# Mamba-2 block with FFN on eight cores: 128-row decay products, skip term by ScalarE, B and C by kind of product, fillers, a new call order, folded squares

### What does this kernel compute?

```python
# u: 16 x 256 x 256; D_INNER 512, D_STATE 128, 8 heads of 64, CHUNK 32
x = u + mamba2(layernorm(u));  x = x + ffn(layernorm(x))
# mamba2
zxbcdt = einsum("bld,ed->ble", u, W_in)                 # z 512, xBC 768, dt 8
xBC = silu(conv4(xBC) + conv_b);  x, B, C = split(xBC)
dt = softplus(dt_raw + dt_bias);  A = -exp(A_log);  A_cs = cumsum(dt * A)
y[l] = sum_{s<=l} (C[l].B[s]) exp(A_cs[l]-A_cs[s]) dt[s] x[s] + D * x[l]
yg = y * silu(z)
out = (yg * rsqrt(mean(yg*yg) + eps) * rms_w) @ W_out.T
# ffn: both weights rounded to MXFP4 in blocks of 32, then
x = gelu(x @ w_up + up_bias) @ w_down + down_bias
```

### What does the change do?

- Decays: the operand `cs_s` gets a copy per sequence with zeros in the other sequence's rows, so that its products contract over 128 rows and not 64, and the mask is a product in fp32r and not bf16. GpSimd spreads the sums over the heads in four halves.
- The skip term: ScalarE writes D times x into the PSUM bank (`seed`, four instructions a chunk), and the matmuls accumulate on it; 16 matmuls go.
- B and C: the products are called by kind, high by high first, each kind as soon as its operands are there.
- Fillers: `stay_warm` matmuls between the input transposes and after dt (18 in place of 15), and five `fill_in` of two each.
- The squares: GpSimd adds the halves of the 512 squares, and TensorE sums two tiles, not four.
- The row constants come by a broadcast DMA and not by a matmul; the identity is made ahead of the other masks.
- VectorE gives the low parts of w_x and the clamp of the weight rounding to GpSimd, the rounding of w_B and w_C and -A to ScalarE; two of its steps of the rounding of each weight become one.
- New orders of the calls on all engines.

```diff
@@ TensorE, decays
-                pe.wait_ge(cs_in, 3)
-                pe.wait_ge(cs_spread, j + 1)
+                pe.wait_ge(cs_in, 3 + 2 * s)
                 for half, ps in enumerate(ps_seg[b]):
-                    last = pe.matmul(ps[:, :], cs_s[r, tok(i if i == j else SEQ_TILES)],
-                                     cs_heads[r, j, half * 512:half * 512 + 512], start=True, stop=i != j)
+                    pe.wait_ge(cs_spread, 2 * j + half + 1)
+                    last = pe.matmul(ps[:, :], cs_s[:, s, tok(i if i == j else SEQ_TILES)],
+                                     cs_heads[:, j, half * 512:half * 512 + 512], start=True, stop=i != j)
                     if i == j:
-                        last = pe.matmul(ps[:, :].rearrange("p (h q) -> p h q", q=P), ident_b[:, :],
-                                         never_b[:, :].unsqueeze(1).broadcast_to([P, HEADS // 2, P]), start=False, stop=True)
+                        last = pe.matmul(ps[:, :].rearrange("p (h q) -> p h q", q=P), ident_r[:, :],
+                                         never_r[:, :].unsqueeze(1).broadcast_to([P, HEADS // 2, P]), start=False, stop=True)
@@ skip term
-                for m in range(KI):
-                    pe.matmul(ps_y[c % 2][:, tok(m)], diag_d[:, m, :], xbc[:, X_TILE + m, tok(c)], start=(m == 0), stop=False)
+            def seed(c):
+                if c == 0:
+                    act.wait_ge(silu, XT)
+                    act.wait_ge(zs, KI)
+                if c >= 2:
+                    act.wait_ge(yg_ok, c - 1)
+                for m in range(KI):
+                    last = act.activation(ps_y[c % 2][:, tok(m)], xbc[:, X_TILE + m, tok(c)], ACT.Copy, scale=d_skip[:, m:m + 1])
+                last.then_inc(seeded, 1)
@@ squares
+            def fold_squares(c):
+                pool.wait_ge(sq, c + 1)
+                half = D_INNER // 2
+                pool.tensor_tensor(ysq[:, 0:half], ysq[:, 0:half], ysq[:, half:], ALU.add).then_inc(folded, 1)
...
-                pe.wait_ge(sq, c + 1)
-                for k in range(KI):
-                    last = pe.matmul(ps_ssq, ysq[:, tok(k)], tri[:, P - 1:P], start=(k == 0), stop=(k == KI - 1))
+                pe.wait_ge(folded, c + 1)
+                for k in range(2):
+                    last = pe.matmul(ps_ssq, ysq[:, tok(k)], tri[:, P - 1:P], start=(k == 0), stop=(k == 1))
@@ B and C
+            def in_bc(s, part):
+                if part == 0:
+                    pe.wait_ge(wbchi, 1)
+                    pe.wait_ge(xnhi, s + 1)
+                elif part == 1:
+                    pe.wait_ge(xnlo, s + 1)
+                else:
+                    pe.wait_ge(wbclo, 1)
+                a, b = ((0, 0), (0, 1), (1, 0))[part]
@@ fillers
+            def fill_in():
+                pe.wait_ge(dts, 2)
+                stay_warm(2, ps_t0)
@@ TensorE order up to the second chunk
             turn_tile(0, 3, ps_xn, xnT)
-            stay_warm(4)
-            in_bc(0)
-            in_bc(1)
+            in_bc(0, 0)
+            in_bc(0, 1)
+            in_bc(1, 0)
+            in_bc(0, 2)
+            in_bc(1, 1)
+            in_bc(1, 2)
             in_dt(0)
+            stay_warm(1)
+            stay_warm(1)
             in_dt(1)
             in_x(2)
+            fill_in()
             in_x(3)
             in_x(4)
             in_x(5)
+            fill_in()
+            fill_in()
+            in_z(0)
             running_sums()
-            in_z(0)
+            fill_in()
             in_z(1)
             in_z(2)
             in_z(3)
+            fill_in()
+            chunk_turn(0)
+            chunk_decay(0)
             chunk_cb(0)
-            chunk_decay(0)
             chunk_decay(1)
-            chunk_turn(0)
-            skip(1)
-            skip(0)
+            chunk_decay(2)
             chunk_turn(1)
-            chunk_decay(2)
             chunk_y(0)
@@ GpSimd
             rstd_norm(0, 0)
             rstd_norm(0, 1)
+            low_bc()
+            low_x(0)
+            low_x(1)
             split_z(0)
-            split_z(1)
-            diagonal()
             dt_plus_one()
             dt_lost()
             dt_end()
-            spread_cs(0)
-            spread_cs(1)
+            split_z(1)
+            scale_out()
+            spread_cs(0, 0)
+            spread_cs(0, 1)
+            spread_cs(1, 0)
+            spread_cs(1, 1)
             chunk_in(1)
-            scale_out()
-            rstd_gated(0)
+            fold_squares(0)
             chunk_in(2)
+            rstd_gated(0)
+            clamp(0)
+            fold_squares(1)
@@ weight rounding on VectorE
-            def q_clamp(w):
-                dve.tensor_scalar(q_c[w][:, :], q_c[w][:, :], FP4_TOP, -FP4_TOP, ALU.min, ALU.max).then_inc(q_step[w], 1)
-            def q_up(w):
-                dve.tensor_scalar(bits, bits, HALF_STEP, None, ALU.add).then_inc(q_step[w], 1)
-            def q_cut(w):
-                dve.tensor_scalar(bits, bits, STEPS, None, ALU.bitwise_and).then_inc(q_step[w], 1)
+            def q_step_down(w):
+                dve.tensor_scalar(bits, bits, ON_FP4, ON_FP4, ALU.add, ALU.subtract).then_inc(q_step[w], 1)
```

More of the change, by code:

```diff
@@ L76 @@
 Q_SCALES = Q_AMAX + 3
-Q_UNIT, Q_CLAMP, Q_UP, Q_CUT, Q_DONE = (Q_SCALES + i for i in range(1, 6))
+Q_UNIT, Q_CLAMP, Q_STEP, Q_DONE = (Q_SCALES + i for i in range(1, 5))
 E_BC = HEADS + 2 * D_STATE
 N_ROWS = 2 * HEADS + D
[L82 to L89, removed]
 def block_of(b):
     return b // len(BLOCKS), *BLOCKS[b % len(BLOCKS)]
-def pooled(b):
-    s, i, j = block_of(b)
-    return s in POOLED and i != j
 def heads(ap):
@@ L152, in mamba_ffn_layer @@
         row_keep, row_low, row_s, row_l, row_one = (params[:, i:i + 1] for i in range(params.shape[1] - 5, params.shape[1]))
-        row_in = sb("row_in", [1, N_ROWS])
         spread = sb("spread", [P, N_ROWS])
-        dtb = spread[:, 0:HEADS]
+        dtb, a_log = spread[:, 0:HEADS], spread[:, HEADS:2 * HEADS]
         dnb = spread[:, 2 * HEADS:]
@@ L333, in _ @@
             sp.dma_start(params[:, :], columns).then_inc(ld_params, 16)
+            sp.dma_start(spread[:, :], rows.unsqueeze(0).broadcast_to([P, N_ROWS])).then_inc(ld_rows, 16)
             sp.dma_start(wz[:, :, :], w_z.rearrange("(k p) e -> p k e", p=P)).then_inc(ld_wz, 16)
@@ L352, in rstd_norm, with spread_cs @@
                                    ALU.pow).then_inc(rs[n], 1)
[L354 to L358, removed]
-                                   ALU.mult).then_inc(cs_spread, 1)
[L361 to L365, removed]
+            def spread_cs(i, half):
+                pool.wait_ge(cs_in, 1)
+                n = HEADS // 2
+                at = cs_heads[:, i, half * n * P:(half + 1) * n * P].rearrange("p (h q) -> p h q", h=n)
+                pool.tensor_tensor(at, row_head[:, half * n:(half + 1) * n].unsqueeze(2).broadcast_to([P, n, P]),
+                                   cs_l[:, tok(i)].unsqueeze(1).broadcast_to([P, n, P]),
+                                   ALU.mult).then_inc(cs_spread, 1)
             def chunk_in(c):
@@ L430, in _, with low_bc @@
[L430 to L437, removed]
+            def low_bc():
+                pool.wait_ge(wbchi, 1)
+                low(pool, wx_p[:, 1, :, 0:E_BC], wx[:, :, 0:E_BC], wx_p[:, 0, :, 0:E_BC]).then_inc(wbclo, 1)
@@ L438, in _, with low_x, clamp @@
+            def low_x(k):
+                pool.wait_ge(wxhi, k + 1)
+                low(pool, wx_p[:, 1, k, E_BC:], wx[:, k, E_BC:], wx_p[:, 0, k, E_BC:]).then_inc(wxlo, 1)
+            def clamp(w):
+                pool.wait_ge(q_step[w], Q_UNIT)
+                pool.tensor_scalar(q_c[w][:, :], q_c[w][:, :], FP4_TOP, -FP4_TOP, ALU.min, ALU.max).then_inc(q_step[w], 1)
+            pool.memset(ident[:, :], 0.0).then_inc(const_step, 1)
+            pool.wait_ge(const_step, 1)
             pool.affine_select(out=ident[:, :], in_=ident[:, :], compare_op=ALU.not_equal, fill=1.0, base=0,
@@ L439, in _ @@
                                pattern=[[-1, P]], channel_multiplier=1).then_inc(const_step, 1)
+            pool.memset(eps[:, :], EPS).then_inc(const_step, 1)
+            pool.memset(minus_half[:, :], -0.5).then_inc(const_step, 1)
+            pool.memset(never[:, :], NEVER).then_inc(const_step, 1)
+            pool.memset(tri[:, :], 1.0).then_inc(const_step, 1)
+            pool.memset(after[:, :], 1.0).then_inc(const_step, 1)
+            pool.memset(one[:, :], 1.0).then_inc(const_step, 1)
@@ L440, in _ @@
+            pool.memset(dA_rows[:, :, :], 0.0).then_inc(const_step, 1)
+            pool.wait_ge(const_step, 9)
             pool.affine_select(out=tri[:, :], in_=tri[:, :], compare_op=ALU.is_ge, fill=0.0, base=0,
                                pattern=[[1, P]], channel_multiplier=-1).then_inc(const_step, 1)
-            for below in (never, after):
+            for below in (after, never):
                 pool.affine_select(out=below[:, :], in_=below[:, :], compare_op=ALU.is_gt, fill=0.0, base=0,
@@ L463, in _ @@
```

(74 more changed lines are left out.)

260 lines of the change are left out of this document (98 added, 162 removed).

### Where does the old version spend its time?

How to read it: one execution, slowest core, us unless ns; L and a number is a source line. 1 busy time by engine, 2 the same in 40 slices (tenths; PEclk the granted TensorE clock), 3 DMA queues, 4 the chain that set the end, 5 groups by cost and what they waited for, 6 DMA issues and landing times.

```text
span 82.6 us, 1487 instructions; the slowest of 8 cores (80.3 to 82.6 us)
## 1 busy us (share of the span) xinstructions
PE 76.1 (92%) x548; PEld 65.1 (79%) x548; DVE 64.4 (78%) x127; ACT 43.6 (53%) x79; POOL 34.5 (42%) x56
## 2 busy tenths in 40 slices
PE   0899999999999989999999999999999969999950
PEld 0886999988777855957697886999899939999940
DVE  0276689899999996997949997979789888997030
ACT  6000291529996499559910701645595789945000
POOL 5435029954204940067009104279106705925400
PEclk9999999999999999999999999999999999999999
DMA  0989999970000000000000000000000000000303
GB/s 0 222 154 270 312 315 325 317 256 15 0 0 0 0 0 0 4 0 0 0 8 0 0 0 0 4 12 0 0 0 0 0 0 8 0 0 0 127 0 127
DMA packets 2905, 5.11 MB, mean 62 GB/s; under 512 B 337, under 2 KB 2130, under 8 KB 2642
## 3 DMA queue, kind: packets, MB, share of 16 engines
q1 hardware_dynamic: 2898, 5.02, 20.8%
HBM read 4.50 MB, written 0.52 MB: 61 GB/s over the span
## 4 chain that ended last, share of the span: by engine, by line
PE 78%; issue 7%; POOL 7%; ACT 3%; DVEq 1%; DVE 1%; POOLq 0%
PE ps_d L819 9%; PE ps_d L656 8%; PE ps_z L806 7%; PE ps_m L774 5%; POOL cs_heads L357 5%; PE ps_z L792 5%; PE ps_m L889 4%; PE ps_d L825 4%; PE ps_z L875 4%; PE ps_m L671 3%; PE ps_m L777 3%; PE ps_m L875 2%; PE ps_t L744 2%; PE ps_z L889 2%; PE ps_t L875 2%
## 5 line engine op out<-in xcount | busy, mean ns | idle before, releaser
L656 PE MATMUL ps_d<-ident 128*128 128x128 f32 x30 | 7.0, 414 | 2.4 <-POOL ident L438 2.4
L376 POOL TENSOR_TENSOR rstd_y<-rstd_y,minus_half 128x1 f32<-128x1 f32 x4 | 3.2, 806 | 14.0 <-DVE rstd_y L1092 14.0
L656 PEld LDWEIGHTS ps_d<-ident 128*128 128x128 f32 x30 | 6.4, 318 | 3.1 <-POOL ident L438 2.4
L1067 DVE SCALAR_TENSOR_TENSOR xbc<-ps_m,params,xbc 128x510 f32<-128x510 f32 (+2 forms) x12 | 8.3, 741 | 0.4 <-ACT xbc L482 0.4
L527 ACT ACTIVATE decay<-ps_m 128x512 f32<-128x512 f32 x10 | 5.4, 595 | 4.9 <-PE ps_m L774 4.0
L819 PE MATMUL ps_d<-wout,yg 128*128 128x256 f32 x32 | 7.8, 386 | 0.0
L819 PEld LDWEIGHTS ps_d<-wout,yg 128*128 128x128 f32 x32 | 5.8, 190 | 1.0 <-issue 0.2
L371 POOL TENSOR_TENSOR xdt<-x_tok,dt 128x512 f32<-128x512 f32 x3 | 3.1, 1041 | 7.5 <-ACT x_tok L520 7.5
L806 PE MATMUL ps_z<-gmat,xdt 128*64 128x128 f32 x96 | 6.2, 278 | 0.0
L671 PE MATMUL ps_m<-xn_h,wx_p 128*128 128x256 f32 (+1 forms) x24 | 5.7, 322 | 0.0
L357 POOL TENSOR_TENSOR cs_heads<-params,cs_l 128x1024 fp32r<-128x1024 f32 x2 | 3.8, 1902 | 4.7 <-DVE cs_s L1058 4.7
(11 more groups left out here) (183 smaller groups left out, 235.0 us busy)
## 6 DMA issues: line engine op xcount, KB each, us to landing
up_raw<-up_q SPq DMA_DIRECT2D x1, 1024.0 KB, 10.8
dn_raw<-down_q SPq DMA_DIRECT2D x1, 1024.0 KB, 13.0
xin<-x SPq DMA_DIRECT2D x2, 256.0 KB, 3.9
wx<-w_x SPq DMA_DIRECT2D x1, 512.0 KB, 7.2
wz<-w_z SPq DMA_DIRECT2D x1, 512.0 KB, 8.2
wout<-w_out SPq DMA_DIRECT2D x1, 512.0 KB, 13.7
out<-outb SPq DMA_DIRECT2D x4, 128.0 KB, 1.7
wx<-w_x SPq DMA_DIRECT2D x1, 264.0 KB, 5.7
```

Of the source, the lines that this page charges most:

```text
L656: pe.matmul(bank[:, 0:P], ident[:, :], ident[:, :], start=True, stop=True)
L1067: dve.scalar_tensor_tensor(a[:, :, back:], p[:, :, 0:SEQ - back], cw[:, j, TAPS - 1 - back:TAPS - back], a[:, :, back:], ALU.mult, ALU.add ...
```

### What were the times without the change?

| | before |
|---|---|
| time, median of 3 (lowest to highest) | 84.66 us (84.51 to 84.77) |
| span of the profiled execution, slowest core (all cores) | 82.6 us (80.3 to 82.6) |
| TensorE busy | 76.1 us, 92% |
| TensorE weight loads | 65.1 us, 79% |
| VectorE busy | 64.4 us, 78% |
| ScalarE busy | 43.6 us, 53% |
| GpSimd busy | 34.5 us, 42% |
| TensorE waits for others by the waits | 2.4 us for the identity, 0.6 us and 0.3 us |
| identity ready on GpSimd; first transpose of the input | 2.35 us; 8.95 us |
| first exponents of a block on TensorE; first exp on ScalarE (behind a table load of 1.28 us) | 30.06 us; 32.08 us |
| first product of decays and x on TensorE | 36.56 us |
| last matmul of the chain ends | 79.4 us |

### What was predicted before the run?

TensorE was taken to bound the kernel, VectorE close behind. From 84.66 us, 7.6 us of TensorE work leaves, 3 us of it lost to waits, the early stage even: minus 4.6 gives 80.1 us, between 78.2 and 82.5 us.

### What happened to the run time?

Change in run time: -3.4%.

The changed kernel takes 81.59 us (median of 4, 81.27 to 81.97), the kernel before 84.62 us beside it: a ratio of 0.9655, 95% interval 0.9628 to 0.9682, 3.0 us less (84.6 x 0.0345 = 2.9 by the ratio). Ratios leave out executions in which one die ran at a lower clock or the slowest core lagged, as happens with every kernel here.

The account below looks back on a forecast made before the run.

Parts of the forecast that it names:

- 7.6 us of TensorE work in the chunk stage: TensorE work claimed to leave the chain: 3.6 us skip, 1.6 us sums of squares, 2.4 us decays and masks.
- The 3.6 us for the skip: Chunk stage, TensorE: the skip's 32 records leave; sixteen had taken 1.79 us, so 3.6 us less.
- The 1.6 us for the squares: Chunk stage, TensorE: a sum of squares takes 0.79 us; half of it saved four times, 1.6 us less.
- The 2.4 us for the decays: TensorE: 0.25 us less for each of eight decay and mask pairs, some 0.4 us on four other products.
- VectorE lighter by 2.8 us in this stage: Behind 30 us, VectorE loses a clamp and one more 0.69 us step for each weight, 2.8 us in all.
- 3 us lost to waits: Of TensorE's 7.6 us, 3 us are lost: VectorE becomes nearer limit, ScalarE gets seeds, the fold lengthens each chunk's chain.
- VectorE as the nearer limit: Behind 30 us VectorE loses 2.8 us, less than TensorE loses, and so becomes the nearer limit.
- The fold on GpSimd: Adding halves of the squares puts a GpSimd step in each chunk's chain; part of the 3 us lost to waits.
- The stage ahead of the first exp as even: Up to 30 us: dropped TensorE work and sooner B and C against fifteen fillers, about 3.5 us; counted as no change.
- a saving of 2.5 us: Up to 30 us, TensorE: the matmul for the constants (1.2 us) and four warm-up products (1.32 us) go.
- a cost of 3.5 us for TensorE fillers: Up to 30 us, TensorE: fifteen fillers of 0.22 to 0.33 us come, about 3.5 us.
- The feared case: GpSimd delays first decays by 5 us or more, folds and clamps queue: with fillers 86 us; slower at all 0.07.

### Why was the prediction right, and where its sizes were off?

The prediction said 80.1 us, faster, with 78.2 to 82.5 us as the range: 84.66 us, minus 7.6 us of TensorE work in the chunk stage (from the first exp of a decay to the first gelu), plus 3 us lost to new waits, with the stage ahead of the first exp even. The kernel takes 81.59 us, a ratio of 0.9655 (0.9628 to 0.9682). Measured by its own terms: 4.4 us less in the chunk stage where it had 4.6 us, and 1.6 us more ahead of it where it had nothing.

**Main cause.** The change took work off TensorE where TensorE was the limit. In the chunk stage TensorE was busy without a gap before (30.89 of 30.89 us), and the change took 6.2 us of work from it. The stage shrank by 4.4 us, to 26.50 us, where VectorE, busy for 26.24 us of it, had no idle time left. Each cut put back alone gives its share, and the shares add up to the whole, 2.9 + 1.3 + 0.6 = 4.8 us for 4.4 us. The lengths of the chunk stage below are the same on all eight cores of a profile within 0.1 us, but for those in brackets:

| kernel | first tap to first exp | chunk stage | first gelu to end |
|---|---|---|---|
| before | 17.0 us | 30.9 us | 19.5 to 19.9 us |
| changed | 19.0 us (one core 19.4) | 26.5 us | 19.5 to 19.8 us |
| skip products back on TensorE | 19.0 us (two cores 19.4, 19.5) | 29.4 us | 19.4 to 19.6 us |
| folds of the squares left out | 19.0 us (up to 20.3) | 27.8 us | 20.0 to 20.2 us |
| decays over 64 rows, bf16 mask | 19.1 us (up to 19.3) | 27.1 us | 19.5 to 19.9 us |
| last rounding step in two, on VectorE | 19.0 us (up to 19.4) | 27.6 us (29.1 to 29.2 with a lowered clock) | 20.0 to 20.4 us |
| without the ten fill_in matmuls | 19.0 us | 26.5 us | 19.6 to 20.0 us |
| first rounding step behind the first product of decays | 18.1 us (up to 18.3) | 29.6 us (30.5 to 30.9 with a lowered clock) | 19.6 to 19.8 us |

In time, the skip products alone put back gave 0.998 (0.9946 to 1.0015) of the time before, nearly the whole net gain; the folds alone left out 0.983 (0.971 to 0.995); 1.2 to 1.4 us of VectorE work alone put back 0.986 (0.9815 to 0.9906). So work added to either engine counts, nearly in full. What taking more from one of them alone would give, no run shows.

**The price of the three cuts.** The 3.6 us for the skip measured 2.75 us in time, net of ScalarE's seeds (5.1 us busy, for 4 us estimated). The 1.6 us for the squares measured 1.5 us. The 2.4 us for the decays were mis-sized: from start to start, all decay and mask products took 7.1 us before and 5.9 us after, 1.2 us less, and with 64 rows and the bf16 mask back the chunk stage grew by only 0.6 us (27.1 against 26.5). A product of 128 rows in the middle of others takes 0.23 us, as the prediction had it, but the first one behind other work takes 0.31 to 0.48 us, and the four products without a mask got no shorter (1.3 us before, 1.5 us after). The sum of 7.6 us was 6.2 us in TensorE's busy time.

**VectorE lighter by 2.8 us in this stage.** This step missed. Two clamps and two rounding steps left, but the rounding steps of the down weights that came in, and steps held up by GpSimd, took their place: VectorE was busy for 26.23 us of the stage before and 26.24 us after.

**3 us lost to waits.** Of 7.6 us the stage gave 4.4 us, so 3.2 us were lost. That the size fits is partly luck: TensorE lost 1.4 us less work than forecast, and with VectorE 2.8 us lighter, as forecast, it would have been at 23.4 us and TensorE at 23.3 us, so that VectorE would have explained next to nothing of the 3 us. VectorE as the nearer limit did come true, because its work did not fall. The fold on GpSimd, named beside it, was no cost: without it the kernel was slower.

**The stage ahead of the first exp as even.** This is the step that failed by most. The first exp came at 33.70 us and not at 32.08 us: the first tap 0.34 us sooner, and the first exp 19.02 us and not 17.06 us behind it. The prediction let a saving of 2.5 us (the matmul for the constants and four warm-up products) and a cost of 3.5 us for TensorE fillers balance. The cost was not on the path as far as it was tried: seventeen fillers came (the prediction counted fifteen), and with the ten fill_in matmuls among them taken out the ratio was 0.9615 (0.9567 to 0.9662), no change. The saving hardly shows: ScalarE's first tap came at 11.58 us and not 11.97 us on the quickest core, and at 13.89 us and not 14.21 us on the slowest, where it waited for the broadcast row constants; why no more of it arrived was not taken apart.

The stretch from the first tap to the first exp, 17.06 us before and 19.02 us after, followed VectorE, which was busy for 18.91 us of it. VectorE got the first step of the weight rounding (1.14 us) among its taps, and its last subtraction of `dA_rows` (64 elements a partition) went from 0.23 to 1.26 us because GpSimd's low part of w_z ran beside it. With that rounding step moved behind the first product of decays this stretch took 18.1 to 18.3 us, 0.7 to 0.9 us less; with the subtraction called two taps later it took 17.9 to 18.0 us on three cores, 1.0 to 1.1 us less. On undisturbed cores the two add up to the 2.0 us that it had grown. The subtraction took 0.21 us on five of the eight cores then, and on the other three met GpSimd's next instruction.

The Trainium skill, page "SBUF — State Buffer", section "Who interferes with whom", says that a VectorE instruction with two SBUF inputs contends with a GpSimd instruction that reads SBUF, and that whoever comes second waits for the whole of the other; the trace agrees, with VectorE's 1.93 us instruction ending 0.08 us behind GpSimd's 1.90 us one.

**What that loss bought.** With the first rounding step moved back behind the first product of decays, the kernel got 2.2 us slower (0.9911, 0.9866 to 0.9956). The chunk stage took 29.6 us, 3.1 us more: 1.1 us for the step, and 2.2 us because three steps of VectorE's search for the block maxima now ran into GpSimd instructions (1.53, 0.94 and 1.53 us for 0.68, 0.42 and 0.68 us), less 0.4 us for one that no longer did. TensorE's wait of 1.81 us for VectorE was followed by a lower granted clock on four of the eight cores, whose stage took 30.5 to 30.9 us. What could still be had is the 1.0 us of the blocked subtraction. It was not turned into time here (80.7 to 83.0 us in four executions): on three cores the subtraction met the next GpSimd instruction (1.37 to 1.93 us), on two others the rounding step waited for its load, and the slowest core sets the time.

**The feared case** (GpSimd delays the first decays by 5 us) did not come: GpSimd sat idle for 6.35 us ahead of the spread of the sums, waiting for VectorE.

**Late loads.** The slowest core waited 2.3 us for the broadcast row constants ahead of its first tap. Their wait moved behind the taps gave 81.22 us, 0.9602 (0.9566 to 0.9639), at most 0.5 us: on a core with late loads the next load takes the place of the first. The cores differ almost only in when this stage begins: in the changed kernel VectorE's first tap starts between 12.4 and 14.7 us and the spans run from 77.5 to 79.8 us, with the stages behind it alike but for 0.4 us on one core.

What stays open: the products of B and C by kind, the broadcast of the row constants, the seven further warm-up products and the new orders were not put back one by one, so their shares of the time up to the first exp are not known.

### What carries over to other kernels?

Before pricing what leaves the busiest engine, write down the busy time of the second one in the same stage, with what will leave it and what the new order will bring in: here 30.9 against 26.2 us leaves 4.7 us to be had as long as the second engine's time stays as it is, and it did, though four of its steps had gone. A stage in which the busiest engine changes must be summed again on the new one, its small instructions too, for which a neighbour on GpSimd is the price. Ten fillers in TensorE's gaps cost nothing here, so a count of an engine's work is no price until it is on the path. Moving an instruction moves those behind it too, and they can meet another engine's work: a move of 1.1 us cost 3.1 us here.

### What did the runs show of the hardware?

- A VectorE instruction of 64 elements (two inputs in SBUF) took 0.21 us alone and up to 1.93 us beside GpSimd, and one of 1024 elements 0.68 us alone and 1.53 us beside GpSimd; a GpSimd sum of 32 elements took 1.21 us beside a VectorE step of 1.22 us and 0.25 us alone. The taps, with one input in PSUM, kept 0.65 us from start to start beside both; by the same section of that page of the Trainium skill an instruction with one SBUF input outside the two-port modes does not contend, and the trace agrees.
- Products over 64 rows that alternate with a bf16 mask over 128 rows took 0.43 and 0.32 us, the same over 128 rows in fp32r 0.23 and 0.23 us. Which of the two, the rows or the type, is the cause was not taken apart.
- A TensorE wait of 1.81 us in the chunk stage was followed by a granted clock of 0.83 over 10 us and by 32 records of products at 2.92 us for 1.99 us on that core. The same wait stood on all eight cores; the clock fell there on four of them, and stayed at 1.0 on the others.
